# A hand-ordered ViT block on one core: another order in the first slots of each quad, in the late slot and in the prologue

## The chip, the cores and the metric

One core of a Trainium2 chip runs the whole kernel. The metric is the device time of one execution in microseconds: 439.48 us is the median of three runs (438.77 to 441.93). The engines meant below are TensorE (PE; its weight loads are PEld), VectorE (DVE), ScalarE (ACT), GpSimd (POOL) and the DMA queue of SyncE (SP). Each executes its own list in order and waits on semaphores for the others.

## The reference

A batch of 32 images (64x64x3) is cut into patches of 8, 16 and 32 pixels; each patch becomes a token of 192 numbers, and a class token goes in front, so that an image has T = 85 tokens. One transformer block follows:

```
h = concat(cls, patches @ W + b for the three patch sizes)      # 32 x 85 x 192
x = layernorm(h); q, k, v = x @ Wq, x @ Wk, x @ Wv              # 8 heads, 64 / 64 / 96 wide
scores = (q/8 + r_w_bias) k^T + relative_shift((q/8 + r_r_bias) r_k^T)
h = h + softmax(scores) v @ Wo + bo
h = h + gelu(layernorm(h) @ W_in^T + b_in) @ W_out
```

## The kernel before, in words

The images are worked on in eight **quads** of four (NQ = 8, G = 4), 340 token rows each, which make three tiles of 114, 114 and 112 rows. A quad has eight **slots** (HALVES): slot k carries image k // 2 and half k % 2 of its heads through the softmax. A fixed table, PLAN (PLAN_FIRST for quad 0, PLAN_LAST for quad 7), says which dense items an engine does in part 0, 1 or 2 of a slot; every engine walks the same table in the same order, so that the table sets each engine's program. The items are: "xt" (transposes of the normalized x, for the next quad), "qk" 0 to 7 (eight chunks of q and k of the next quad, q in even and k in odd items), "v" 0 to 2, "wo" 0 to 2 (output projection tiles of the quad before), "norm2", "x2t", "up", "down" (the feed-forward part of the quad before).

Around the items each slot has the attention steps. On PE: `weighted_values` (values of an image, three slots late), `rel` (a band of relative scores), `content` (scores), `probs_transpose` (four transposes into pt_ps, two slots late; in even slots ahead of the dense items, by `probs_ahead`). On DVE: the band's bias add (arena_r<-work_ps), sums and reciprocals of the probabilities, the scores' add (st_sb), maximum and shift. ACT takes exponentials and copies out of PSUM. In quads 1 to 7 slot 4 ends without exponentials: the GELU table is loaded there, "up" follows in slot 5, and the exponentials of slots 4 and 5 come after it (GELU_AT).

The products need float32 and run as five passes on split operands: w_hi, w_lo and x_hi, x_lo for the first 128 input rows, w_bhi, w_blo and x_b for the other 64. ACT rounds x_hi out of the transposes, DVE subtracts to get x_lo and the low half of x_b. PE takes PSUM work banks in a fixed rotation (`BANK_OF`, `take`); in quads 1 to 7 "xt", "qk", "v" and "rel" share the two banks PRE_BANKS, and "wo", "x2t", "up" and "down" the two POST_BANKS. "xt" takes both its banks at once.

A band goes through DRAM: DVE writes it to a ring of two buffers (raw_sb), SP stores it with four DMAs and, when they have landed, loads it skewed with two DMAs (`skew`). DVE may overwrite a buffer only when its store has landed (`rel` in the DVE program, first line). SP also moves the values into their layout with twelve DMAs for a quad (`move_values`). After the patch products, the PROLOGUE list fills the pipeline for quad 0.

Of the kernel before, what the change touches and what calls it, by code (L numbers as in the profile page):

```python
# [260 lines left out]
def build(nc, ins, out):  # L261
    with ExitStack() as ctx:
# [209 lines left out]
        def _(sp):  # L472
# [31 lines left out]
            def move_values(q, par):  # L504

                wait(sp, ot_full, (q - 1) * G)
                if q == 1:
                    sp.wait_ge(w_split, 6)
# [806 lines left out]
```

## Time and profile before

| | us |
|---|---|
| runs | 438.77, 439.48, 441.93 |
| profiled execution | 441.45 |
| its span, first to last instruction | 439.3 |
| PE busy | 407.6 |
| DVE busy | 264.2 |
| ACT busy | 176.8 |
| POOL busy | 91.7 |

The profiled execution lies 1.97 us over the median of the runs, and 2.15 us of its time lie outside its span. Busy time of PE holds the modelled ends of pipelined matmuls; where two starts are compared below, their distance is what a step takes out of PE's time. The middle quads repeat almost to the hundredth: 46.0 us each.

### The profile page before, as it was taken

To read this page: it belongs to the slowest core of one execution; us is meant where nothing else is said; L and a number is where in the kernel's file an instruction comes from. 1 tells how busy PE (TensorE), PEld (TensorE's weight loads), DVE (VectorE), ACT (ScalarE), POOL (GpSimd) and SP (SyncE) were. 2 spreads that over 40 slices of the span, in tenths; PEclk is the share of its full clock that TensorE was granted. 3 is DMA by queue.
4 is the path that set the end of the run, shared out by engine and by line. 5 is a ranking of instruction groups with operands and counts; after the bars stand their busy time and mean duration, and the time that the engine had idled before them with its cause. 6 is when DMAs were issued, how large, how long until landed. Compare 5 with 4: busy or idle time off the path is not lost.

```text
span 439.3 us, 12462 instructions
## 1 busy us (share of the span) xinstructions
PE 407.6 (93%) x5040; PEld 373.3 (85%) x5040; DVE 264.2 (60%) x684; ACT 176.8 (40%) x360; POOL 91.7 (21%) x124
## 2 busy tenths in 40 slices
PE   7999987979998999899989998999999998979977
PEld 3998876969988899889988998999889998869876
DVE  1136567575758766685848574857486756782421
ACT  0113531433373336433653356233824373245332
POOL 3041532220212122210312131202221212221110
PEclk9999995868999999999999999999999999968999
DMA  7977645342443233431453154305432344310000
GB/s 248 388 211 235 199 108 131 86 118 74 107 100 93 62 70 99 106 87 35 108 117 79 40 126 101 96 23 127 94 85 54 81 102 99 78 32 1 26 1 25
DMA packets 43689, 44.49 MB, mean 101 GB/s; under 512 B 27008, under 2 KB 35728, under 8 KB 43632
## 3 DMA queue, kind: packets, MB, share of 16 engines
q1 hardware_dynamic: 42144, 42.72, 37.2%
q10 hardware_dynamic: 1456, 0.95, 0.8%
q8 instruction: 40, 0.66, 0.6%
q14 instruction: 17, 0.14, 0.1%
q0 software_dynamic: 32, 0.02, 0.1%
HBM read 20.11 MB, written 15.23 MB: 80 GB/s over the span
## 4 chain that ended last, share of the span: by engine, by line
PE 52%; issue 26%; DVE 7%; POOL 6%; DMA 3%; SPq 3%; ACT 2%; POOLq 0%; DVEq 0%; ACTq 0%
PE work_ps L890 10%; PE work_ps L848 9%; PE work_ps L736 8%; PE ot_ps L834 4%; PE work_ps L694 4%; PE pt_ps L816 3%; PE work_ps L750 3%; POOL arena_p L625 3%; PE work_ps L762 3%; PE s_ps L804 2%; POOL h_bo L601 2%; DVE arena_r L1142 2%; PE work_ps L760 2%; PE work_ps L876 2%; DMA arena_r<-in_pix 2%
## 5 line engine op out<-in xcount | busy, mean ns | idle before, releaser
L625 POOL TENSOR_TENSOR arena_p<-arena_p,precip 85x340 f32<-85x340 f32 x64 | 48.0, 750 | 243.4 <-DVE precip L1176 243.4
L967 ACT ACTIVATE arena_p<-shifted 85x340 f32<-85x340 f32 x64 | 30.4, 485 | 82.4 <-DVE shifted L1165 82.3
L1174 DVE TENSOR_REDUCE psums<-arena_p 85x4 f32<-85x340 f32 x64 | 31.4, 490 | 48.3 <-ACT arena_p L967 48.3
L1142 DVE TENSOR_TENSOR arena_r<-work_ps,rel_bias 106x508 f32<-106x508 f32 x64 | 40.8, 681 | 27.8 <-PE work_ps L762 23.4
L848 PE MATMUL work_ps<-w_o,arena_o 128*114 128x192 f32 (+1 forms) x288 | 52.1, 336 | 1.6 <-ACT arena_o L985 1.6
L976 ACT COPY arena_p<-pt_ps 85x340 f32<-85x340 f32 x64 | 27.9, 436 | 58.7 <-PE pt_ps L816 58.6
L890 PE MATMUL work_ps<-w_out,hid 128*114 128x192 f32 (+1 forms) x288 | 50.2, 328 | 0.6 <-ACT hid L998 0.6
L848 PEld LDWEIGHTS work_ps<-w_o,arena_o 128*114 128x114 f32 (+1 forms) x288 | 47.8, 183 | 2.1 <-issue 1.9
L890 PEld LDWEIGHTS work_ps<-w_out,hid 128*114 128x114 f32 (+1 forms) x288 | 46.0, 178 | 0.9 <-issue 0.8
L816 PE MATMUL pt_ps<-ident,arena_p 85*85 85x85 f32 x256 | 33.0, 253 | 8.6 <-POOL arena_p L625 7.1
L760 PE MATMUL work_ps<-p_sb,q_sb 64*64 64x127 f32 x512 | 36.2, 280 | 3.0 <-ACT q_sb L949 2.6
L816 PEld LDWEIGHTS pt_ps<-ident,arena_p 85*85 85x85 f32 x256 | 28.2, 161 | 12.6 <-POOL arena_p L625 8.9
L834 PE MATMUL ot_ps<-arena_p,arena_v 85*32 85x85 f32 x1536 | 36.3, 243 | 2.4 <-ACT arena_p L976 1.6
L834 PEld LDWEIGHTS ot_ps<-arena_p,arena_v 85*32 85x32 f32 x1536 | 29.8, 112 | 8.7 <-issue 6.4
L762 PE MATMUL work_ps<-p_sb,q_sb 64*42 64x127 f32 x512 | 35.6, 279 | 0.0
L1165 DVE TENSOR_TENSOR shifted<-st_sb,smax 85x340 f32<-85x340 f32 x64 | 34.2, 534 | 2.2
L760 PEld LDWEIGHTS work_ps<-p_sb,q_sb 64*64 64x64 f32 x512 | 28.4, 136 | 7.5 <-issue 3.7
L998 ACT ACTIVATE hid<-work_ps,b_in 128x340 f32<-128x340 f32 (+2 forms) x54 | 27.6, 511 | 16.2 <-PE work_ps L876 15.7
L1163 DVE TENSOR_REDUCE smax<-st_sb 85x4 f32<-85x340 f32 x64 | 31.6, 494 | 0.4
L1155 DVE TENSOR_TENSOR st_sb<-s_ps,arena_r 85x340 f32<-85x340 f32 x64 | 29.6, 503 | 2.1 <-DMA arena_r<-r_scratch 2.1
L958 ACT COPY v_tiles<-work_ps 114x384 f32<-114x384 f32 (+1 forms) x48 | 22.2, 474 | 19.1 <-PE work_ps L750 19.1
L1133 DVE COPY k_sb<-work_ps 128x340 f32<-128x340 f32 x32 | 16.1, 504 | 20.7 <-PE work_ps L736 20.7
(117 smaller groups left out, 832.9 us busy)
## 6 DMA issues: line engine op xcount, KB each, us to landing
r_scratch<-arena_r SPq DMA_DIRECT2D x64, 127.0 KB
arena_r<-r_scratch SPq DMA_DIRECT2D x32, 212.5 KB
arena_v<-v_tiles SPq DMA_DIRECT2D x16, 240.0 KB
arena_v<-in_w SPq DMA_DIRECT2D x4, 576.0 KB, 10.7
arena_v<-v_tiles SPq DMA_DIRECT2D x16, 144.0 KB
arena_r<-in_pix SPq DMA_DIRECT2D x2, 768.0 KB, 7.6
r_scratch<-arena_r SPq DMA_DIRECT2D x32, 43.7 KB
out_h<-y_sb SPq DMA_DIRECT2D x16, 85.5 KB
```

The lines of the kernel that those rows point to most:

```text
L625: nc.gpsimd.tensor_tensor(probn[:, buf], prob[:, buf], precip[:, buf].unsqueeze(2).to_broadcast([T, HH, T]), ALU.mult).then_inc(probn_done, 1)
L736: last = nc.tensor.matmul(bank[:, 0:NT], w[:, c:c + 128], x[:, :], start=(p == 0), stop=(p == len(passes_of) - 1))
L760: nc.tensor.matmul(banks[half][0:LATE_AT, w:w + RW], early(rows, hh), p_sb[rows, hh, T - EARLY_T:T - EARLY_T + RW], start=True, stop=True)
L762: yield half, nc.tensor.matmul(banks[half][LATE_AT:LATE_AT + LATE_T, w:w + RW], late(rows, hh), p_sb[rows, hh, 0:RW], start=True, stop=True)
L816: last = nc.tensor.transpose(pt_ps[0:T, hh * T:(hh + 1) * T], probn[:, buf, hh, :], ident[0:T, 0:T])
L834: last = nc.tensor.matmul(ot_ps[row:row + 32, c * T:(c + 1) * T], v_sb[0:T, par, img, 2 * hh + half, v0:v0 + 32], pt_sb[:, buf, hh, :], st ...
L848: last = nc.tensor.matmul(bank[0:rows, 0:D], ot_sb[:, c, t0:t0 + rows], w_o[:, c, :], start=(c == 0), stop=(c == OC - 1))
L890: last = nc.tensor.matmul(bank[0:rows, 0:D], hid[:, m, t0:t0 + rows], w_out[:, m, :], start=(m == 0), stop=(m == MH - 1))
L1142: nc.vector.tensor_tensor(raw_sb[0:LATE_AT + LATE_T, n % RAW_RING, :, half, :], ps[0:LATE_AT + LATE_T, 0:HH * RW].rearrange("p (h w) -> p ...
L1163: nc.vector.reduce_max(smax[:, half], st_sb[:, half], AX.X).then_inc(max_done, 1)
L1165: nc.vector.tensor_tensor(shifted[:, half], st_sb[:, half], smax[:, half].unsqueeze(2).to_broadcast([T, HH, T]), ALU.subtract).then_inc(sh ...
L1174: nc.vector.reduce_sum(psums[:, buf], prob[:, buf], AX.X).then_inc(sum_done, 1)
```

## The change

Nine things are edited together; the amount of computation stays the same, except in the tail.

1. Quads 1 to 6, slots 0 to 2: "wo" 0 stands ahead of "xt", "wo" 1 moves from slot 2 to slot 1 ahead of "qk" 0, and "qk" 5, 6 and 7 move later, the last two to slot 2.
2. Slot 6 of quads 1 to 6 does its probability transposes behind "down" 0, no longer ahead of it (`probs_ahead`).
3. "qk" and "up" take the passes on x_hi first, and their first chunk waits for x_hi alone, then for x_lo at pass 2 and for x_b at pass 3.
4. PROLOGUE does the band of image 1 ahead of the values.
5. SP's prologue stores both first bands at once, loads both, and moves the values of tiles 0 and 1 before the third band's store and those of tile 2 behind it. The semaphore raw_wr becomes one for each of the two buffers.
6. The first loads: w1 and the first quarter of the pixels stand ahead of the bias, and the pixels come in four loads, each waited for by its own patch tile.
7. In quad 7 "down" 1 moves from slot 7 to the tail, and the tail's order is new: "wo" 1, "down" 1, "wo" 2, "down" 2.
8. The last quad's feed-forward is one part of 340 columns, not two of 228 and 112.
9. The last quad's residual rows are written to xn instead of h1.

```diff
 PLAN = {
-    (0, 0): [("xt", 0)],
-    (0, 1): [("wo", 0)],
-    (1, 0): [("qk", 0), ("qk", 1), ("qk", 2)],
-    (1, 1): [("qk", 3), ("qk", 4), ("qk", 5)],
-    (1, 2): [("qk", 6), ("qk", 7)],
-    (2, 0): [("wo", 1)],
+    (0, 0): [("wo", 0)],
+    (0, 1): [("xt", 0)],
+    (1, 0): [("wo", 1), ("qk", 0), ("qk", 1)],
+    (1, 1): [("qk", 2), ("qk", 3), ("qk", 4)],
+    (1, 2): [("qk", 5)],
+    (2, 0): [("qk", 6), ("qk", 7)],
...
-TAIL = [("down", NQ - 2, 2), ("wo", NQ - 1, 1), ("wo", NQ - 1, 2), ("x2t", NQ - 1, 0)]
+TAIL = [("wo", NQ - 1, 1), ("down", NQ - 2, 1), ("wo", NQ - 1, 2), ("down", NQ - 2, 2), ("x2t", NQ - 1, 0)]
 TAIL += [("up", NQ - 1, m) for m in range(MH)]
-TAIL += [("down", NQ - 1, 0), ("x2t", NQ - 1, 1)]
-TAIL += [("up", NQ - 1, MH + m) for m in range(MH)]
-TAIL += [("down", NQ - 1, 1), ("down", NQ - 1, 2)]
+TAIL += [("down", NQ - 1, j) for j in range(len(TILES))]
...
-PROLOGUE = ([("qk", 0, m) for m in range(2 * QM)] + [("rel", 0, 0)] + [("v", 0, j) for j in range(len(TILES))]
-            + [("xt", 1, 0), ("rel", 0, 1)])
+PROLOGUE = ([("qk", 0, m) for m in range(2 * QM)] + [("rel", 0, 0), ("rel", 0, 1)]
+            + [("v", 0, j) for j in range(len(TILES))] + [("xt", 1, 0)])
...
-    return slot % 2 == 0 and not edge(q)
+    return slot % 2 == 0 and not edge(q) and slot != GELU_AT[q] + 1
...
+            sp.dma_start(w_tok1, ins["w1"]).then_inc(ld["w1"], 16)
+            sp.dma_start(pix[:, 0], ins["pix"][:, 0]).then_inc(ld["pix0"], 16)
             sp.dma_start(b_tok[:, :, :], ins["b_tok"]).then_inc(ld["btok"], 16)
-            sp.dma_start(w_tok1, ins["w1"]).then_inc(ld["w1"], 16)
-            for part in range(2):
-                subs = slice(2 * part, 2 * part + 2)
-                sp.dma_start(pix[:, subs], ins["pix"][:, subs]).then_inc(ld[f"pix{part}"], 16)
+            for sub in range(1, SUB):
+                sp.dma_start(pix[:, sub], ins["pix"][:, sub]).then_inc(ld[f"pix{sub}"], 16)
...
-            skew(0, 0)
-            move_values(0, 0)
-            skew(0, 1)
+            store_band(0, 0)
+            store_band(0, 1)
+            load_band(0, 0)
+            load_band(0, 1)
+            move_values(0, 0, (0, 1))
+            store_band(0, 2)
+            move_values(0, 0, (2,))
+            load_band(0, 2)
+            skew(0, 3)
...
-                passes_of = [(w_hi, x_hi), (w_hi, x_lo), (w_lo, x_hi), (w_bhi, x_b), (w_blo, x_b)]
+                passes_of = [(w_hi, x_hi), (w_lo, x_hi), (w_hi, x_lo), (w_bhi, x_b), (w_blo, x_b)]
                 for p, (w, x) in enumerate(passes_of):
-                    if i == 0 and p in (0, 3):
-                        evacuated(pe, "xt", q, 0, p // 3)
+                    if i == 0 and p == 0:
+                        pe.wait_ge(x_hi_done, 2 * q + 1)
+                    if i == 0 and p in (2, 3):
+                        evacuated(pe, "xt", q, 0, p - 2)
...
             def tail(q, par):
                 weighted_values(lagged(q, par, 0, LAG_VALUES))
                 probs_transpose(lagged(q, par, 0, LAG_PROBS))
-                for kind, quad, n in TAIL[:2]:
+                for kind, quad, n in TAIL[:1]:
                     work[kind](quad, quad % 2, n)
                 probs_transpose(lagged(q, par, 1, LAG_PROBS))
                 weighted_values(lagged(q, par, 2, LAG_VALUES))
-                for kind, quad, n in TAIL[2:]:
+                for kind, quad, n in TAIL[1:]:
```

PE, slots 0 and 1 of a middle quad, before (ident,xn is "xt", w_o is "wo", x_hi,w_hi is the first pass of a "qk" chunk; only the first chunk is shown):

```order
L804 MATMUL s_ps<-k_sb,q_sb 85x85 x8
L816 MATMUL pt_ps<-ident,arena_p 85x85 x4
L723 MATMUL work_ps<-ident,xn 128x114 x2
L723 MATMUL work_ps<-ident,xn 128x112
L723 MATMUL work_ps<-ident,xn 64x114 x2
L723 MATMUL work_ps<-ident,xn 64x112
L848 MATMUL work_ps<-w_o,arena_o 114x192 x6
L736 MATMUL work_ps<-x_hi,w_hi 128x340
L736 MATMUL work_ps<-x_lo,w_hi 128x340
L736 MATMUL work_ps<-x_hi,w_lo 128x340
```

The same place now:

```order
L817 MATMUL s_ps<-k_sb,q_sb 85x85 x8
L829 MATMUL pt_ps<-ident,arena_p 85x85 x4
L861 MATMUL work_ps<-w_o,arena_o 114x192 x6
L734 MATMUL work_ps<-ident,xn 128x114 x2
L734 MATMUL work_ps<-ident,xn 128x112
L734 MATMUL work_ps<-ident,xn 64x114 x2
L734 MATMUL work_ps<-ident,xn 64x112
L861 MATMUL work_ps<-w_o,arena_o 114x192 x6
L749 MATMUL work_ps<-x_hi,w_hi 128x340
L749 MATMUL work_ps<-x_hi,w_lo 128x340
L749 MATMUL work_ps<-x_lo,w_hi 128x340
```

One projection tile now stands between the transposes of the probabilities and those of x, and a second one between those of x and the first chunk.

DVE, the same slot, before, from the band's add to the next sums:

```order
L1142 TENSOR_TENSOR arena_r<-work_ps,rel_bias 106x4x127 x2
L1174 TENSOR_REDUCE psums<-arena_p 85x4
L1176 RECIPROCAL precip<-psums 85x4
L1155 TENSOR_TENSOR st_sb<-s_ps,arena_r 85x340 x2
L1125 TENSOR_TENSOR x_lo<-work_ps,x_hi 128x340
L1125 TENSOR_TENSOR x_b<-work_ps,x_b 64x340
L1163 TENSOR_REDUCE smax<-st_sb 85x4
L1165 TENSOR_TENSOR shifted<-st_sb,smax 85x340
L1183 TENSOR_TENSOR h<-work_ps,h_bo 114x192
L1186 BN_STATS ln_stats<-h 114x6
```

And now:

```order
L1149 TENSOR_TENSOR arena_r<-work_ps,rel_bias 106x4x127 x2
L1181 TENSOR_REDUCE psums<-arena_p 85x4
L1183 RECIPROCAL precip<-psums 85x4
L1162 TENSOR_TENSOR st_sb<-s_ps,arena_r 85x340 x2
L1190 TENSOR_TENSOR h<-work_ps,h_bo 114x192
L1193 BN_STATS ln_stats<-h 114x6
L1170 TENSOR_REDUCE smax<-st_sb 85x4
L1172 TENSOR_TENSOR shifted<-st_sb,smax 85x340
L1132 TENSOR_TENSOR x_lo<-work_ps,x_hi 128x340
L1132 TENSOR_TENSOR x_b<-work_ps,x_b 64x340
```

The two subtractions that the first chunk needs stand behind four instructions that were behind them.

SP, the start of quad 0, before (r_scratch<-arena_r stores a band, arena_r<-r_scratch loads it, arena_v<-v_tiles moves values):

```order
L525 DMA r_scratch<-arena_r 10x1016
L531 DMA arena_r<-r_scratch 80x8x85
L531 DMA arena_r<-r_scratch 5x8x85
L513 DMA arena_v<-v_tiles 80x768
...
L513 DMA arena_v<-v_tiles 5x768
L523 DMA r_scratch<-arena_r 32x1016
L523 DMA r_scratch<-arena_r 11x1016
```

And now:

```order
L521 DMA r_scratch<-arena_r 10x1016
L519 DMA r_scratch<-arena_r 32x1016
...
L531 DMA arena_r<-r_scratch 80x8x85
L531 DMA arena_r<-r_scratch 5x8x85
L531 DMA arena_r<-r_scratch 80x8x85
L531 DMA arena_r<-r_scratch 5x8x85
L509 DMA arena_v<-v_tiles 80x768
```

The second band's store and load stand ahead of the twelve moves of values.

## Rows read from the trace of the kernel before

**Rows 1.** The page: busy time by engine; granted clock in 40 slices of 11 us.

```profile
PE 407.6 (93%) x5040; PEld 373.3 (85%) x5040; DVE 264.2 (60%) x684; ACT 176.8 (40%) x360; POOL 91.7 (21%) x124
PEclk9999995868999999999999999999999999968999
```

**Rows 2.** Timeline of PE, quads 2 and 3: start, length, instruction, idle before.

```profile
167.72 0.84 PE L804 MATMUL s_ps<-k_sb,q_sb 64*85 64x85 f32 x16
168.49 0.53 PE L816 MATMUL pt_ps<-ident,arena_p 85*85 85x85 f32 x4
168.86 0.76 PE L861 MATMUL work_ps<-ident,x 114*128 114x114 f32 x6
...
178.60 0.84 PE L804 MATMUL s_ps<-k_sb,q_sb 64*85 64x85 f32 x16
180.63 0.53 PE L816 MATMUL pt_ps<-ident,arena_p 85*85 85x85 f32 x4 [1.19 <-POOL arena_p L625]
...
190.12 0.53 PE L816 MATMUL pt_ps<-ident,arena_p 85*85 85x85 f32 x4
190.95 0.78 PE L723 MATMUL work_ps<-ident,xn 114*128 114x114 f32 x6 [0.30 <-DVE arena_r L1142]
191.57 2.12 PE L848 MATMUL work_ps<-w_o,arena_o 128*114 128x192 f32 x12
193.39 0.45 PE L736 MATMUL work_ps<-x_hi,w_hi 128*128 128x340 f32 x1
```

**Rows 3.** Timeline of DVE in slot 0 of quad 3.

```profile
189.53 1.28 DVE L1142 TENSOR_TENSOR arena_r<-work_ps,rel_bias 106x508 f32<-106x508 f32 x2 [0.90 <-PE work_ps L762]
...
191.36 0.93 DVE L1155 TENSOR_TENSOR st_sb<-s_ps,arena_r 85x340 f32<-85x340 f32 x2
192.21 0.50 DVE L1125 TENSOR_TENSOR x_lo<-work_ps,x_hi 128x340 fp32r<-128x340 f32 x1
...
193.27 0.50 DVE L1163 TENSOR_REDUCE smax<-st_sb 85x4 f32<-85x340 f32 x1
...
194.24 0.35 DVE L1183 TENSOR_TENSOR h<-work_ps,h_bo 114x192 f32<-114x192 f32 x1
194.62 0.36 DVE L1186 BATCH_NORM_STATS2 ln_stats<-h 114x6 f32<-114x192 f32 x1
```

**Rows 4.** Timeline of SP's queue in quad 0: start, length of the issuing, DMAs.

```profile
48.46 0.72 SPq L523 DMA_DIRECT2D r_scratch<-arena_r  x2
...
52.55 8.49 SPq L513 DMA_DIRECT2D arena_v<-v_tiles  x12
61.14 0.79 SPq L523 DMA_DIRECT2D r_scratch<-arena_r  x2
```

**Rows 5.** Timeline of all engines in quad 0, slots 2 to 4.

```profile
65.22 1.28 DVE L1142 TENSOR_TENSOR arena_r<-work_ps,rel_bias 106x508 f32<-106x508 f32 x2 [2.57 <-DMA r_scratch<-arena_r]
...
68.10 0.93 DVE L1155 TENSOR_TENSOR st_sb<-s_ps,arena_r 85x340 f32<-85x340 f32 x2 [0.98 <-DMA arena_r<-r_scratch]
...
71.50 0.44 PE L760 MATMUL work_ps<-p_sb,q_sb 64*64 64x127 f32 x1 [2.63 <-ACT q_sb L949]
```

**Rows 6.** Busy time by stretch, quad 0: stretch, length, engines, granted clock, DMA share, GB/s.

```profile
72.00:80.00 8.00, 8.00 (x103) 7.12 (x97) 4.63 (x11) 1.56 (x3) 1.25 (x2) 0.50 0.38 96
```

**Rows 7.** Timeline of PE: the first patch tile of 16 pixels; the first transposes of quad 1.

```profile
10.97 1.21 PE L694 MATMUL work_ps<-k_sb,arena_r 128*128 128x192 f32 x6 [1.30 <-DMA arena_r<-in_pix]
...
95.94 1.37 PE L723 MATMUL work_ps<-ident,xn 114*128 114x114 f32 x6 [1.38 <-DVE arena_r L1142]
```

**Rows 8.** Busy time of line 876 ("up") alone: a middle quad, the tail's two parts.

```profile
217.20:222.60 5.40, 5.27 (x30) 4.62 (x30) 1.00 0.32 83
421.90:425.70 3.80, 3.61 (x30) 3.45 (x30) 1.00 0.00 0
429.20:432.65 3.45, 3.36 (x30) 3.39 (x30) 1.00 0.10 28
```

**Rows 9.** Timeline of ACT in the tail: the copy of an image's weighted values.

```profile
411.88 0.56 ACT L985 COPY arena_o<-ot_ps 128x510 f32<-128x510 f32 x1
```

More of the change, by code:

```diff
@@ L343, in build @@
         h1 = sb("h1", [128, 3, D])
+        rows1 = [h1] * (NQ - 1) + [xn]
         ln2_stats = sb("ln2_stats", [128, 3, 6])
@@ L389, in build @@
         rel_bias_done = sem("rel_bias_done")
-        raw_wr = sem("raw_wr")
+        raw_wr = [sem(f"raw_wr{r}") for r in range(RAW_RING)]
         rel_ld = [sem(f"rel_ld{r}") for r in range(REL_RING)]
@@ L502, in load_quad, with move_values @@
                                  h_rows[q * NT + t0:q * NT + t0 + rows, :]).then_inc(h_ld[par], 16)
[L504 to L508, printed above, removed]
+            def move_values(q, par, tiles):
+                if tiles[0] == 0:
+                    wait(sp, ot_full, (q - 1) * G)
+                    if q == 1:
+                        sp.wait_ge(w_split, 6)
                 for move, (j, rows, img, tokens) in enumerate(V_MOVES):
+                    if j not in tiles:
+                        continue
                     if move == 0 or V_MOVES[move - 1][0] < j:
@@ L567, in _ @@
                 if q + 1 < NQ:
-                    move_values(q + 1, (q + 1) % 2)
+                    move_values(q + 1, (q + 1) % 2, range(len(TILES)))
                     skew(q + 1, 0)
@@ L863, in x2t, with up @@
                     last.then_inc(full, 1)
-            def up(q, par, n):
-                part, m = divmod(n, MH)
-                cols = columns(*tile_parts(q)[part])
+            def up(q, par, m):
                 c = WIN + m * 128
-                bank, full = take("up", q, n)
+                bank, full = take("up", q, m)
                 if m == 0:
                     pe.wait_ge(w_split, 6)
-                passes_of = [(w_hi, x2_hi), (w_hi, x2_lo), (w_lo, x2_hi), (w_bhi, x2_b), (w_blo, x2_b)]
+                passes_of = [(w_hi, x2_hi), (w_lo, x2_hi), (w_hi, x2_lo), (w_bhi, x2_b), (w_blo, x2_b)]
                 for i, (w, x) in enumerate(passes_of):
-                    if m == 0 and i in (0, 3):
-                        evacuated(pe, "x2t", q, part, i // 3)
-                    last = nc.tensor.matmul(bank[:, cols], w[:, c:c + 128], x[:, cols], start=(i == 0),
+                    if m == 0 and i == 0:
+                        pe.wait_ge(x2_hi_done, 2 * q + 1)
+                    if m == 0 and i in (2, 3):
+                        evacuated(pe, "x2t", q, 0, i - 2)
+                    last = nc.tensor.matmul(bank[:, 0:NT], w[:, c:c + 128], x[:, :], start=(i == 0),
                                             stop=(i == len(passes_of) - 1))
@@ L884, in down @@
                     pe.wait_ge(ld["out"], 16)
-                for part, (a, _) in enumerate(tile_parts(q)):
-                    if j == a:
-                        for m in range(MH):
-                            evacuated(pe, "up", q, part * MH + m)
+                if j == 0:
+                    for m in range(MH):
+                        evacuated(pe, "up", q, m)
                 for m in range(MH):
@@ L986, in outputs_copy, with x2t, up @@
                                ot_ps[:, 0:OC * T].rearrange("p (c t) -> p c t", c=OC)).then_inc(ot_evac, 1)
-            def x2t(q, par, part):
-                cols = columns(*tile_parts(q)[part])
+            def x2t(q, par, _):
                 for k, (rows, dst) in enumerate(((KA, x2_hi), (KB, x2_b))):
-                    ps, _ = filled(act, "x2t", q, part, k)
-                    nc.scalar.copy(dst[0:rows, cols], ps[0:rows, cols]).then_inc(x2_hi_done, 1)
-            def up(q, par, n):
-                part, m = divmod(n, MH)
-                cols = columns(*tile_parts(q)[part])
-                ps, free = filled(act, "up", q, n)
-                nc.scalar.activation(hid[:, m, cols], ps[:, cols], ACT.Gelu, bias=b_in[:, m:m + 1]).then_inc(free, 1)
+                    ps, _ = filled(act, "x2t", q, 0, k)
+                    nc.scalar.copy(dst[0:rows, :], ps[0:rows, 0:NT]).then_inc(x2_hi_done, 1)
+            def up(q, par, m):
+                ps, free = filled(act, "up", q, m)
+                nc.scalar.activation(hid[:, m, :], ps[:, 0:NT], ACT.Gelu, bias=b_in[:, m:m + 1]).then_inc(free, 1)
             def gelu_table():
@@ L1029, in tail @@
                         probs_copy(lagged(q, par, slot, LAG_PROBS))
-                for kind, quad, n in TAIL[2:]:
+                for kind, quad, n in TAIL:
                     if kind in work:
```

61 lines of the change are left out of this document (30 added, 31 removed).

## The prediction

> **What bounds the kernel now.** I read the page first, by engine and by slice, then the timeline of PE in a middle quad, then the timeline of the engine that ends each of PE's waits. The page has PE at 407.6 of 439.3 us and the next engine, DVE, at 264.2 [rows 1]. So PE's list sets the time: whatever delays PE counts whole, whatever another engine does counts only where PE waits for it. The clock line shows where PE itself is slowed: it is at 9 nearly everywhere and falls in slice 6 (65.9 to 76.9 us), slice 8 (87.9 to 98.8) and slice 35 (384 to 395). In the fall of slice 6 PE is busy for 8.00 of 8.00 us at a granted clock of 0.50 [rows 6], which is the lower of its two levels, 1.2 of 2.4 GHz: work for 4 us takes 8. In a middle quad the clock stays up, and PE waits in two places that repeat. In slot 6 the transposes of the probabilities wait 1.19 us for POOL; in slot 0 the transposes of x wait 0.30 us for the band's add on DVE [rows 2].
>
> How much a wait takes is better read from distances between starts. Content to probability transposes is 0.77 us in slot 4, where nothing waits, and 2.03 in slot 6: the wait takes 1.26. The probability transposes take 0.37 in slot 4 and 0.83 in slot 0, ahead of "xt": 0.46 [rows 2]. PE's busy times overlap each other, so the idle figures understate: five quads of them give 5 x (1.19 + 0.30) = 7.45 us, distances give 5 x (1.26 + 0.46) = 8.6. I take the distances. (The Trainium skill, "Perfetto Trace Analysis", section Identifying the Most-Contended Engine, says that a matmul busy share is a poor measure of headroom, because pipelined instructions look smaller in the trace. Going by it one would take the larger sum, by the busy figures the smaller.)
>
> **The change part by part.** Gains are summed against the profiled execution, 441.45 us (439.3 of span and 2.15 around it), which is 1.97 over the median of the runs; the same gain is then taken off the median.
>
> *First loads.* PE waits 1.30 us for pixels at the first tile of 16-pixel patches [rows 7]. The pixels now come in four loads, each awaited by its own tile, and the bias no longer stands ahead. The gain lies between 0 (another load of the start ends last) and 1.30; I take 1.2, because that first tile now needs one load of a quarter less than half the bytes ahead of it.
>
> *Quad 0.* SP stores the first band at 48.46, spends 8.49 us on issuing twelve moves of values from 52.55, and only then stores the second band, at 61.14 [rows 4]. DVE waits 2.57 us for a store to land before its next band, then 0.98 for a load, and PE's next band stands at 71.50 after 2.63 us of waiting for ACT's copy of q, which is behind the same chain [rows 5]. With the second store some 10 us earlier both DMA waits go, 2.57 + 0.98 = 3.55, and PE's band comes about 3.6 earlier. The moves of values start later by two stores and two loads, at some 0.8 us each of issuing [rows 4], and the values are needed only by the weighted values of three slots later; that costs nothing, as long as the moves of tile 2, now behind a third store, are not late. If they are, the gain is eaten by at most the length of half the moves, 4.2. I take 3.6. ACT's part of the wait, about 2 us, stays, and I take it that the clock still falls.
>
> *Quad 1, slot 0.* "xt" waits 1.38 us for the band's add [rows 7]; the projection tile that now stands ahead of it is 1.82 us of PE's time by starts (191.57 to 193.39) [rows 2] and covers the wait. With the same surplus of distance over idle as above (0.46 - 0.30) this is 1.5. Bounds: below nothing, 2.6 lost, if the first chunk then waits for DVE as DVE waits for a store [rows 5]; 1.5 above.
>
> *Slot 0 of quads 2 to 6, slot 6 of quads 1 to 5.* In slot 6 "down" 0 now stands ahead of the transposes; it is a projection of the same kind and longer than 1.26 us, so the wait for POOL is covered. Behind it the next link is the weighted values, whose data are a slot older. In slot 0 the first projection tile covers the 0.46. What is late next is the first "qk" chunk: its x_lo and x_b stand behind the scores' add, the projection's add with its statistics, the maximum and the shift. DVE ends its wait at 189.53 and was free 0.90 earlier, at 188.63 [rows 3]. What follows on DVE is from the same rows. PE's band is not delayed by the transposes any more, but the add can begin only when the bands are there, so it starts at 188.65 at the earliest and at about 189.5 at the latest. The scores' add starts 1.83 us behind it (189.53 to 191.36) and with the two subtractions takes 1.91 (191.36 to 193.27); the subtractions alone are 1.06 (192.21 to 193.27), so the add is 0.85; maximum and shift are 0.97 (193.27 to 194.24), add and statistics about 0.7 (0.35 + 0.36). So x_lo is done about 1.83 + 0.85 + 0.7 + 0.97 + 0.5 = 4.85 after the start of the band's add, and x_b at 5.4: 193.5 and 194.05 at the earliest. On PE the first projection tile starts 0.37 behind 190.12 less the 1.26 that is gone, about 189.2; with two tiles at 1.82 and "xt" at 0.62 (190.95 to 191.57) the first chunk starts at 193.5, takes two passes on x_hi at some 0.18 each (an "up" pass of the same shape: 5.27 / 30 [rows 8]), and wants x_lo at 193.85 and x_b at 194.05. It just fits at the early end; at the late end PE waits 0.9. I take the early end, since the row shows DVE idle there, and keep 0.9 x 5 = 4.5 as the bound. Sum: 5 x 1.72 = 8.6.
>
> *Slot 6 of quad 6.* The same 1.26, of which I take 1.0, since quad 7 follows another table.
>
> *Tail.* "up" in two parts is busy for 3.61 + 3.36 = 6.97 us, in one part in a middle quad 5.27 [rows 8]: 1.7 gained. The second "wo" tile now comes right behind the copy of the last weighted values (411.88 and 0.56 long [rows 9]) instead of behind a "down" tile; PE's wait there lies between 0 and the 2.63 that it waits for ACT elsewhere [rows 5], against which stands that the chain transposes, copy, "up" is started once, not twice. I take 0.5 for the balance: 1.2 gained. Bounds: 1.7 gained; 4 - 1.7 = 2.3 lost, if the clock falls.
>
> *At nothing:* the order of passes (the same five weight loads and matmuls; it only puts x_lo later), the two semaphores for raw_sb, xn for h1. The first is covered by the two passes on x_hi; without them it is the wait for x_lo priced above.
>
> Sum: 1.2 + 3.6 + 1.5 + 8.6 + 1.0 + 1.2 = 17.1. 441.45 - 17.1 = 424.35 for an execution like the profiled one, 439.48 - 17.1 = 422.4 off the median; I say **422**.
>
> **The rivals.** *The clock stays up in quad 0.* The three falls follow waits in quads 0 and 1 and a gelu stretch late. With two of the waits gone the fall of slice 6 may not happen: 4 us more, 418. Against it: ACT's part of the wait at 71.50 remains. Chance 0.22.
>
> *A smaller gain.* The new order in quad 1 brings its wait back and the clock falls again (4 more), the tail gives nothing (1.2), and x_lo is late by half the bound (2.3): 422 + 7.5 = 429.5, say 430. For it: the walk above has no slack. Chance 0.22.
>
> *Nothing much.* The moves of values are late and eat the 3.6, the tail gives nothing (1.2), and the steady 8.6 is given back at x_b: 422 + 13.4, about 436. That is the case in which the reorder does not do what it says: PE's wait only moves from "xt" to "qk". Chance 0.06.
>
> *Slower.* A single mechanism: the first chunk of each quad waits for DVE's subtractions long enough for the clock to fall, six times. Each fall costs 4 us [rows 6], and the steady gain is gone: 422 + 24 + 8.6 = 455. It decides if x_lo comes over 2 us after PE wants it, as in the 2.63-us wait behind which the clock is at 0.50 [rows 5, 6]; the walk gives 0 to 0.9. The 1.19-us wait that now stands in each quad left the clock at 9 in the middle slices [rows 1, 2]. Chance 0.05. (The Trainium skill, "TensorE: Matmul & The Clock Gate", section HAM oscillation — how this bites in real kernels, tells of a loop in which a wait in every tile throttled the engine anew in every tile. By that rule the time would be this rival's; the trace so far speaks against it, with a wait in every quad and no fall.)
>
> **How the numbers follow.** The forecast has 0.45. The range must leave out no more than 0.2: 412 to 432 holds the forecast, the clock's rival with 4 to 6 us beyond for a second fall that stays away (418 - 4 = 414) and 2 less for the spread that the three runs show, and the smaller gain with the same 2 more; what is out is the 0.11 of the last two and the edges of the others. A measurement of this kernel tells 1% from no change: faster is under 435.1, slower over 443.9. Faster holds the first three, 0.89; same 0.06; slower 0.05.
>
> **What the profile of the changed kernel would show.** Slot 6: the transposes of probabilities without a wait for POOL. Slot 0: "xt" without a wait for DVE, and the first "qk" chunk's third pass with a wait under 0.3 us; over 0.9 and the walk was wrong. A middle quad of 44.3 us, not 46.0. Quad 0: DVE's waits for DMA gone, PE's band near 67, the clock falling once more or not. The start: no wait at the first 16-pixel tile. The tail: one group of "up" near 5.3 us, and a wait at "wo" 1 of under 2.6. Wrong would make it, above all, a band's add that is late on DVE in every quad, or a clock that falls in other places than now.

## The result and the profile after

The changed kernel takes 424.21 us (median of four runs, 422.08 to 425.56) against 440.71 for the kernel before (four runs, 438.77 to 443.11): 0.962 of it, with an interval of 0.957 to 0.967. That is 422.8 us off the median that the prediction started from, where it said 422. The profiled execution takes 425.56 with a span of 423.6, 15.7 us less than the span before. It is the longest of its four, so a second execution with a profile stands beside it (e10, span 424.3, the longest of its six). Of two variants below, e6 and e7, the profiled execution is a slow one, 1.5 and 2.2% above the fastest of its kernel, and only its five middle quads are used.

Busy time by engine and the granted clock (40 slices of 10.6 us) of the changed kernel, against [rows 1]:

```profile
PE 403.1 (95%) x5010; PEld 369.4 (87%) x5010; DVE 263.5 (62%) x682; ACT 175.4 (41%) x352; POOL 91.8 (22%) x124
PEclk9997998789999999999999999999999999989899
```

PE is still the bound. Counted from 0 as in the prediction, the clock is low before in slices 6 to 9, 35 and 36, and now in slices 3, 6 to 8, 35 and 37. The falls of slices 3 and 37 are new.

To see where the time went I cut the span at PE's bands of relative scores, which stand in every second slot. The cuts are the starts of the bands of slot 2 of quad 0, slot 4 of quad 1, slot 0 of quad 2 and slot 0 of quad 7:

| stretch | before | after | after, second | the prediction's terms |
|---|---|---|---|---|
| start to quad 0, slot 2 | 60.00 | 62.31 | 60.72 | -1.2 |
| to quad 1, slot 4 | 60.23 | 52.96 | 54.29 | -3.6 - 1.5 |
| to quad 2, slot 0 | 22.06 | 20.73 | 20.74 | -1.26 (slot 6 of quad 1) |
| to quad 7, slot 0 (five quads) | 229.13 | 219.97 | 220.00 | -2.3 - 5.04 - 1.0 |
| to the end | 67.88 | 67.63 | 68.55 | -1.2 |

The third and the fourth row together are the repeating part: 10.49 us gained where 9.6 was forecast. (Slot 0's wait stands behind its band, so the third row holds one slot 6 and the fourth five slots 0, 5 x 0.46 = 2.3, and five slots 6.) The second row gained more than its 5.1. The first lost, and the last gained 0.25 at most.

PE in slot 6 of quad 2 and slot 0 of quad 3 (start, length, instruction, idle before), against [rows 2]:

```profile
171.69 0.84 PE L817 MATMUL s_ps<-k_sb,q_sb 64*85 64x85 f32 x16
172.46 2.21 PE L900 MATMUL work_ps<-w_out,hid 128*114 128x192 f32 x12
174.50 0.47 PE L829 MATMUL pt_ps<-ident,arena_p 85*85 85x85 f32 x4
...
181.97 0.53 PE L829 MATMUL pt_ps<-ident,arena_p 85*85 85x85 f32 x4
182.34 2.14 PE L861 MATMUL work_ps<-w_o,arena_o 128*114 128x192 f32 x12
184.32 0.75 PE L734 MATMUL work_ps<-ident,xn 114*128 114x114 f32 x6
184.91 2.12 PE L861 MATMUL work_ps<-w_o,arena_o 128*114 128x192 f32 x12
186.76 0.43 PE L749 MATMUL work_ps<-x_hi,w_hi 128*128 128x340 f32 x1
187.03 0.32 PE L749 MATMUL work_ps<-x_hi,w_lo 128*128 128x340 f32 x1
187.18 0.32 PE L749 MATMUL work_ps<-x_lo,w_hi 128*128 128x340 f32 x1
187.34 0.38 PE L749 MATMUL work_ps<-x_b,w_bhi 128*128 128x340 f32 x1
```

No row shows a wait any more. The "down" tile covers POOL in slot 6, one projection tile covers the band's add in slot 0, and the other covers DVE's subtractions. The same slot on DVE, against [rows 3], shows by how little:

```profile
181.64 1.27 DVE L1149 TENSOR_TENSOR arena_r<-work_ps,rel_bias 106x508 f32<-106x508 f32 x2
...
183.46 0.93 DVE L1162 TENSOR_TENSOR st_sb<-s_ps,arena_r 85x340 f32<-85x340 f32 x2
184.59 0.36 DVE L1190 TENSOR_TENSOR h<-work_ps,h_bo 114x192 f32<-114x192 f32 x1 [0.20 <-PE work_ps L861]
...
186.21 0.50 DVE L1132 TENSOR_TENSOR x_lo<-work_ps,x_hi 128x340 fp32r<-128x340 f32 x1
186.74 0.51 DVE L1132 TENSOR_TENSOR x_b<-work_ps,x_b 64x340 fp32r<-64x340 f32 x1
```

x_lo is done at 186.71, 0.05 us before the chunk starts; x_b at 187.25, 0.09 before its pass. The 0.47 us from x_lo to its own pass are no reserve. In quads 1 to 6 the first chunk takes the PSUM bank that holds the first transposes of x (`BANK_OF`), and the instruction that frees it is DVE's subtraction for x_lo. So the chunk's first pass waits for x_lo as well, whatever the order of the passes, and edit 3 moves no wait there. In quad 1, where PE does wait (the row at 98.05 below), its first pass starts 0.05 us behind x_lo too:

```profile
97.50 0.50 DVE L1132 TENSOR_TENSOR x_lo<-work_ps,x_hi 128x340 fp32r<-128x340 f32 x1
```

PE and DVE reach the chunk level with each other; a wait that is left there is too short to be read from these rows.

In quad 0, first SP, then DVE, against [rows 4, 5]:

```profile
51.63 0.85 SPq L519 DMA_DIRECT2D r_scratch<-arena_r  x2
...
53.35 0.72 SPq L519 DMA_DIRECT2D r_scratch<-arena_r  x2
...
57.62 5.69 SPq L509 DMA_DIRECT2D arena_v<-v_tiles  x8
```

```profile
65.14 1.27 DVE L1149 TENSOR_TENSOR arena_r<-work_ps,rel_bias 106x508 f32<-106x508 f32 x2
...
66.97 0.51 DVE L1162 TENSOR_TENSOR st_sb<-s_ps,arena_r 85x340 f32<-85x340 f32 x1
```

The second store is issued at 53.35, not 61.14, and both of DVE's waits for DMA in quad 0 are gone. What stays is PE's wait for ACT's copy of q, and in quad 1 a new one for x_lo:

```profile
70.36 0.29 PE L773 MATMUL work_ps<-p_sb,q_sb 64*64 64x127 f32 x1 [1.91 <-ACT q_sb L959]
...
98.05 0.42 PE L749 MATMUL work_ps<-x_hi,w_hi 128*128 128x340 f32 x1 [1.19 <-DVE x_lo L1132]
```

The two stretches that missed, the start (DVE, then PE) and the tail (ACT, then PE):

```profile
34.38 0.36 DVE L1122 BATCH_NORM_STATS2 ln_stats<-h_in 114x6 f32<-114x192 f32 x1 [1.24 <-DMA h_in<-h_scratch]
36.53 0.38 PE L717 MATMUL pt_ps<-x,y_sb 32*128 32x169 f32 x1 [1.83 <-DVE arena_p L1098]
...
393.25 1.28 ACT L1009 ACT_TABLE_LOAD   x1
394.65 0.56 ACT L995 COPY arena_o<-ot_ps 128x510 f32<-128x510 f32 x1
395.36 0.39 PE L861 MATMUL work_ps<-w_o,arena_o 128*114 128x192 f32 x1 [2.01 <-ACT arena_o L995]
```

Behind both PE works at the lower clock (windows: stretch, length, busy time of PE, PEld, DVE, ACT, POOL, granted clock, DMA share, GB/s):

```profile
38.00:42.00 4.00, 4.00 (x41) 3.17 (x41) 1.67 (x4) 1.32 (x3) 0.00 (x0) 0.50 0.83 262
...
396.00:399.00 3.00, 3.00 (x12) 2.91 (x11) 0.00 (x0) 0.00 (x0) 0.00 (x0) 0.50 0.00 0
```

The wait at the first 16-pixel tile [rows 7] is gone and the patch products end earlier: the last three tiles start at 32.59, not 33.79. But the products on the windows wait for the last tiles' bias adds, these stand on DVE behind the statistics of quad 0, and the statistics wait for the token rows that come back through DRAM: 34.38, where before they started at 34.27. So the gain became a longer wait, and the clock fell behind it.

### The profile page after: what moved, and what is told of

The parts are those of the page before. It is cut to its first block, busy times and chain, and to the rows that moved or that the text cites. A ratio compares the mean times of both kernels' runs of the same rounds, so it can differ in the third digit from the quotient of the medians.

```text
span 423.6 us, 12387 instructions
## 1 busy us (share of the span) xinstructions
PE 403.1 (95%) x5010; PEld 369.4 (87%) x5010; DVE 263.5 (62%) x682; ACT 175.4 (41%) x352; POOL 91.8 (22%) x124
## 4 chain that ended last, share of the span: by engine, by line
PE 86%; DVE 6%; DMA 3%; ACT 2%; issue 2%; SPq 1%; ACTq 0%; POOLq 0%; POOL 0%; DVEq 0%
PE work_ps L749 12%; PE work_ps L900 11%; PE work_ps L861 10%; PE work_ps L763 10%; PE work_ps L887 10%; PE ot_ps L847 7%; PE s_ps L817 5%; PE pt_ps L829 5%; PE work_ps L775 4%; PE work_ps L705 3%; PE work_ps L773 3%; PE pt_ps L676 2%; PE work_ps L734 1%; DVE shifted L1172 1%; PE work_ps L872 1%
## 5 line engine op out<-in xcount | busy, mean ns | idle before, releaser
L861 PE MATMUL work_ps<-w_o,arena_o 128*114 128x192 f32 (+1 forms) x288 | 52.7, 334 | 2.8 <-ACT arena_o L995 2.8
L900 PE MATMUL work_ps<-w_out,hid 128*114 128x192 f32 (+1 forms) x288 | 51.5, 330 | 0.7 <-ACT hid L1005 0.7
L829 PE MATMUL pt_ps<-ident,arena_p 85*85 85x85 f32 x256 | 32.0, 248 | 1.5 <-ACT arena_p L986 1.3
L1005 ACT ACTIVATE hid<-work_ps,b_in 128x340 f32<-128x340 f32 x48 | 26.1, 544 | 13.7 <-PE work_ps L887 13.7
L959 ACT ACTIVATE q_sb<-work_ps,rw_bias 128x340 f32<-128x340 f32 x32 | 17.4, 543 | 28.9 <-PE work_ps L749 28.9
```

What stands on the lines that cost most here:

```text
L829: last = nc.tensor.transpose(pt_ps[0:T, hh * T:(hh + 1) * T], probn[:, buf, hh, :], ident[0:T, 0:T])
L861: last = nc.tensor.matmul(bank[0:rows, 0:D], ot_sb[:, c, t0:t0 + rows], w_o[:, c, :], start=(c == 0), stop=(c == OC - 1))
L900: last = nc.tensor.matmul(bank[0:rows, 0:D], hid[:, m, t0:t0 + rows], w_out[:, m, :], start=(m == 0), stop=(m == MH - 1))
```

## The experiments

The runs of one kernel lie some 2 to 6 us apart, and longer ones have a lower mean clock (last section), so small effects are read from stretches of one execution and large ones from the ratios.

| kernel | ratio to before (interval) | span | to quad 0 slot 2 | to quad 1 slot 4 | five quads | to the end |
|---|---|---|---|---|---|---|
| changed, again (e10) | 0.955 (0.950 to 0.960) | 424.3 | 60.72 | 54.29 | 220.00 | 68.55 |
| e1, old loads | 0.959 (0.954 to 0.964) | 419.2 | 59.91 | 49.99 | 220.05 | 68.51 |
| e2, filler | 0.957 (0.952 to 0.962) | 424.6 | 59.64 | 54.07 | 219.96 | 70.19 |
| e3, tail exchanged | 0.951 (0.946 to 0.956) | 419.0 | 60.49 | 52.71 | 219.94 | 65.12 |
| e4, edit 2 alone | 0.983 (0.978 to 0.988) | 432.4 | 61.22 | 58.24 | 224.13 | 68.09 |
| e5, old prologue | 0.973 (0.968 to 0.977) | 429.1 | 62.81 | 57.98 | 219.96 | 67.62 |
| e6, edit 1 alone | 0.991 (0.987 to 0.995) | | | | 226.11 | |
| e7, old tail | 0.954 (0.948 to 0.960) | | | | 219.91 | |
| e8, filler and tail | 0.949 (0.945 to 0.954) | 418.6 | 59.05 | 54.07 | 219.95 | 64.79 |
| e9, old passes | 0.956 (0.951 to 0.961) | 419.4 | 60.15 | 50.02 | 219.92 | 68.54 |
| e11, e8 and early chunks | 0.940 (0.935 to 0.945) | 416.2 | 58.95 | 51.45 | 220.05 | 65.02 |

**The steady part: edit 2 alone, edit 1 alone.**

```diff
-    return slot % 2 == 0 and not edge(q)
+    return slot % 2 == 0 and not edge(q) and slot != GELU_AT[q] + 1
```

> The kernel before with edit 2 alone: slot 6 of quads 1 to 6 does its probability transposes behind the down tile. Theory A: each of the six waits of 1.19 us for POOL goes, and 1.26 to 1.3 us with it (in the changed kernel the band of relative scores behind slot 6 is 1.2 to 1.4 us nearer in each quad): 6 x 1.28 = 7.7 us, span about 431.6 against 439.3. Rival B: the down tile only takes the place of the wait, and the transposes of x or the values behind it wait instead, so that less than half is left: 435.5 or more.

> The kernel before with edit 1 alone (projection tiles ahead of the transposes of x and of the first chunk). The five middle quads take 229.1 us before, 220.0 in the changed kernel, 224.1 with edit 2 alone, which is 1.0 us a quad where its wait was worth 1.28, since the transposes of x then wait 0.54 for DVE, not 0.30. Theory A: edit 1 takes away the 0.46 us of slot 0 and something of ACT's bank wait, some 0.55 a quad: 226.4; and the two edits are worth more together (9.2) than apart (5.0 + 2.7), because each wait hides part of the other. Rival B: with slot 6 unchanged the first chunk then waits for x_lo, which is in the first two passes here, and nothing is gained: 229.

(e6 is the kernel before with only the PLAN lines of the diff.) Edit 2 alone takes the five quads from 229.13 to 224.13: 5.00 gained. Edit 1 alone: 226.11, 3.02 gained. Together 9.16, so 1.14 more than the sum. Where it hides is seen in PE's rows of quads 2 and 3, first of e4, then of e6:

```profile
188.06 0.29 PE L723 MATMUL work_ps<-ident,xn 114*128 114x114 f32 x1 [0.54 <-DVE arena_r L1142]
```

```profile
180.28 0.30 PE L816 MATMUL pt_ps<-ident,arena_p 85*85 85x85 f32 x1 [1.19 <-POOL arena_p L625]
```

With edit 2 alone PE reaches "xt" earlier while DVE does not, and the wait there grows from 0.30 to 0.54: 0.24 in each of five quads is 1.2 us given back. With edit 1 alone POOL's wait stands as before. Theory A holds for both, though e4's span is 0.8 us over it; rival B of each falls.

**The passes.**

```diff
-                passes_of = [(w_hi, x_hi), (w_lo, x_hi), (w_hi, x_lo), (w_bhi, x_b), (w_blo, x_b)]
+                passes_of = [(w_hi, x_hi), (w_hi, x_lo), (w_lo, x_hi), (w_bhi, x_b), (w_blo, x_b)]
...
-                    if i == 0 and p == 0:
-                        pe.wait_ge(x_hi_done, 2 * q + 1)
-                    if i == 0 and p in (2, 3):
-                        evacuated(pe, "xt", q, 0, p - 2)
+                    if i == 0 and p in (0, 3):
+                        evacuated(pe, "xt", q, 0, p // 3)
```

> The changed kernel with edit 3 taken back for the q and k chunks: the pass on x_lo is again the second, and the first chunk waits for x_lo ahead of its first pass. In a middle quad x_lo is done at 186.71 and the first chunk starts at 186.76 in the changed kernel, x_b is done at 187.25 and its pass starts at 187.34. Theory A: the edit costs and gains next to nothing in the middle quads, since x_lo is done when the chunk starts: five quads in 220.0 to 220.4 us (219.95 with the edit). Rival B: x_lo is on the edge, and each chunk starts later by x_lo's half microsecond: 222 to 223.

219.92 us: the order of the passes costs nothing and gains nothing in the middle quads. The bank named above accounts for that: in either order the chunk can't start before x_lo is done.

**Quad 0.** e5 puts back the old PROLOGUE list and SP's old order; the semaphore for each buffer stays.

> The changed kernel with edits 4 and 5 taken back (order of the PROLOGUE list and of SP's first bands and moves). From the band of slot 2 of quad 0 to that of slot 4 of quad 1 the kernel before takes 60.2 us, the changed kernel 53.0 (50.0 to 54.1 in the variants so far). Theory A: the two waits of DVE for the second band's store and load (2.57 and 0.98) come back, and the clock is low for longer behind them: this stretch is again 58 to 61 us, the span about 429. Rival B: the gain there comes from the new order of quad 1's first slots alone: the stretch stays at 53 to 55, the span within 1 us of 423.6.

The stretch to slot 4 of quad 1 takes 57.98 again, and DVE's waits are back:

```profile
68.24 1.28 DVE L1142 TENSOR_TENSOR arena_r<-work_ps,rel_bias 106x508 f32<-106x508 f32 x2 [2.80 <-DMA r_scratch<-arena_r]
...
71.39 0.93 DVE L1155 TENSOR_TENSOR st_sb<-s_ps,arena_r 85x340 f32<-85x340 f32 x2 [1.25 <-DMA arena_r<-r_scratch]
```

The ratio, 0.973 against 0.962 and 0.955, puts edits 4 and 5 at some 5 to 8 us of 440. That is more than the 3.6 forecast. The waits are priced about right: DVE's are 4.05 us here and 3.55 in the kernel before, and PE waits 2.25 and 2.89 us in this quad where 1.91 is left in the changed kernel. The rest goes with the clock, low from 70 to 84 us here and from 71.5 to 78.5 in the changed kernel.

**The start.**

```diff
-            sp.dma_start(w_tok1, ins["w1"]).then_inc(ld["w1"], 16)
-            sp.dma_start(pix[:, 0], ins["pix"][:, 0]).then_inc(ld["pix0"], 16)
             sp.dma_start(b_tok[:, :, :], ins["b_tok"]).then_inc(ld["btok"], 16)
-            for sub in range(1, SUB):
-                sp.dma_start(pix[:, sub], ins["pix"][:, sub]).then_inc(ld[f"pix{sub}"], 16)
+            sp.dma_start(w_tok1, ins["w1"]).then_inc(ld["w1"], 16)
+            for part in range(2):
+                subs = slice(2 * part, 2 * part + 2)
+                sp.dma_start(pix[:, subs], ins["pix"][:, subs]).then_inc(ld[f"pix{part}"], 16)
...
```

> The changed kernel with edit 6 taken back: bias ahead of w1 and of the pixels, the pixels in two loads. Theory A: the earlier patch products gained nothing, because the windowed keys wait for the last patch tiles' bias adds, which stand on DVE behind the statistics of quad 0, and these wait for a load through DRAM that came no earlier (34.27 us before, 34.38 after); the 1.83 us that PE idles there let its clock fall to 0.50 from 37.7 to 44.3 us, a loss of some 2.3 us. Then the wait is again about 0.5 us, the clock stays at 1.00 there, the content of slot 0 comes about 2.3 us earlier than 58.22, and the span is about 421.3 us, not 423.6. Rival B: the clock falls there because of the new order behind it (two bands in a row): then the 1.3-us wait at the first 16-pixel tile comes back, the clock still falls, and the span is 423.6 to 424.9.

```diff
+            keep_streaming(2)
             windowed_keys()
```

> The changed kernel with two more of the 128x512 filler products on zeros, which the start already has, put between the last patch tile and the windowed keys; nothing that the output needs is changed. They take about 1.7 us of PE's time, inside its wait of 1.83. Theory A (the idle time itself lets the clock fall): the clock stays at 1.00 between 36 and 46 us, the windowed keys start at 36.5 as now, and the span is about 421.3. Rival B (the fall has another cause): no difference, 423.6. Rival C (the filler is late and delays the windowed keys): 0.5 to 1 us slower.

With the old loads the windows' products start at 36.73 after a wait of 1.22 us, with the new ones at 36.53: edit 6 is worth next to nothing there. In the profiled e1 the clock stayed up and slot 2 came at 59.91, not 62.31; its median, 424.63, is no better than the changed kernel's. Of theory A the clock came, the wait of 0.5 us did not. With the filler the wait is gone from the trace and the clock stays up, first e2, then e11, which has it too:

```profile
38.00:42.00 4.00, 3.92 (x53) 3.41 (x52) 2.89 (x7) 1.87 (x5) 0.00 (x0) 1.00 0.83 257
```

```profile
38.00:42.00 4.00, 4.00 (x52) 3.83 (x42) 2.81 (x5) 1.47 (x4) 0.00 (x0) 1.00 0.96 311
```

Slot 2 of quad 0 comes at 59.64, 59.05 and 58.95 in the three executions with the filler, and at 62.31, 60.72, 60.49 and 60.15 in the four with the new loads and PROLOGUE list without it: 1.7 us between the means. Not all of that is the clock, as e9 at 60.15 had no fall there. Work in the idle time kept the clock up: it fell in none of these three, and in four of the five with the new loads and no filler (e5 is the fifth). That the new loads themselves bring the fall is not shown. It came in none of the three with the old loads, but e9 has the new ones, waits 1.76 us and keeps its clock, and e4 with the old ones waits 1.79 and keeps it too. e2's span is 424.6, not the 421.3 of its theory A, as its end took 70.19. In the medians e2 (0.957) can't be told from the changed kernel (0.962 and 0.955).

**The tail.** e7 puts back edits 7 to 9 and the old passes of "up"; e3 exchanges two items:

> The changed kernel with edits 7, 8 and 9 taken back and the passes of up in the old order: the last quad's feed-forward in two parts, down tile 1 of quad 6 in slot 7, the old order of the tail. From the band of slot 0 of quad 7 to the end the kernel before takes 67.9 us, the changed kernel 67.6, its variants with the same tail 68.5 and 70.2. Theory A: the shorter up (5.27 for 6.97) is given back by the wait of the projection tile behind ACT's copy, 2.01 us with the clock low behind it: 67 to 68.5 here, no difference from the changed kernel, span 423 to 424.5. Rival B: the tail gained its 1.2 us and another stretch hid it: 69 us here, span about 425.

```diff
-TAIL = [("wo", NQ - 1, 1), ("down", NQ - 2, 1), ("wo", NQ - 1, 2), ("down", NQ - 2, 2), ("x2t", NQ - 1, 0)]
+TAIL = [("down", NQ - 2, 1), ("wo", NQ - 1, 1), ("wo", NQ - 1, 2), ("down", NQ - 2, 2), ("x2t", NQ - 1, 0)]
...
-                for kind, quad, n in TAIL[:1]:
+                for kind, quad, n in TAIL[:2]:
...
-                for kind, quad, n in TAIL[1:]:
+                for kind, quad, n in TAIL[2:]:
```

> The changed kernel with the tail's first two items exchanged: the down tile 1 of quad 6 ahead of the projection tile 1 of quad 7, both ahead of the next transposes. Theory A: the 2.01-us wait of that projection tile for ACT's copy of the weighted values (behind the load of the gelu table) is covered by the down tile (about 1.97 us), and the clock, which falls to 0.50 from 395.9 to 399.3 behind that wait, stays up (1.7 us); the next projection tile loses its cover and waits about 0.8. Gain 2.0 + 1.7 - 0.8, about 2.9: span 420.7. Rival B: the clock falls for other waits of the tail all the same: gain about 1.2, span 422.4. Rival C: the copy of the third image's values comes later too and the tail gains nothing: 423.6.

The old tail takes 67.88 and 68.09 us in two executions (the kernel before and e4), the new one 67.63, 68.55, 68.51, 70.19, 67.62 and 68.54 in six: no gain. e7's ratio, 0.954, is not above that of the changed kernel either. So the new tail gained nothing that these runs can tell, and the stretch varies by itself: an earlier fall, ahead of the tail, lasts from 3.4 to 10.2 us in these executions. The tail's "up" did get shorter, as the window on line 887 shows beside [rows 8]:

```profile
408.60:414.40 5.80, 5.43 (x30) 4.69 (x30) 1.00 0.05 15
```

The wait of 2.01 us behind ACT's table load took it, and the clock falls behind that wait in all six. With the "down" tile put into the wait, the end takes 65.12, 64.79 and 65.02 in e3, e8 and e11, 3.5 us less on the mean. PE in the tail of e3 and its clock there:

```profile
391.32 2.14 PE L900 MATMUL work_ps<-w_out,hid 128*114 128x192 f32 x12
393.50 2.18 PE L861 MATMUL work_ps<-w_o,arena_o 128*114 128x192 f32 x12
...
392.00:396.00 4.00, 3.94 (x25) 3.50 (x24) 0.77 (x3) 1.67 (x4) 0.75 (x1) 1.00 0.08 22
```

**A faster version.**

> The changed kernel with both additions: two filler products ahead of the windowed keys, and down tile 1 ahead of projection tile 1 in the tail. Theory A: the prologue to the band of slot 2 of quad 0 takes 59.6 us as with the filler alone (62.3 without), the end from the band of slot 0 of quad 7 takes 65.1 as with the tail's exchange alone (67.6 without): span 423.6 - 2.7 - 2.5 = 418.4, median 419 to 421. Rival B: where the clock falls is a matter of each execution, and the filler only lets it fall elsewhere: median no better than with the exchange alone, 0.951 of the kernel before.

e8 takes 419.88 us, 0.949. The tail's exchange alone had 0.951, so the filler's 1.7 us show in the stretch and not in the ratio. e11 also moves chunks 6 and 7 of quad 0's PLAN_FIRST from slot 3 to slot 2:

```diff
-    (2, 0): [("qk", 4), ("qk", 5)],
-    (3, 0): [("qk", 6), ("qk", 7)],
+    (2, 0): [("qk", 4), ("qk", 5), ("qk", 6), ("qk", 7)],
```

> The kernel with the filler and the exchanged tail (span 418.6), and chunks 6 and 7 of quad 1 moved from slot 3 to slot 2 of quad 0. Theory A: PE's wait of 1.91 us at the band of slot 4 is for ACT's copy of chunk 6, which stands behind the exponentials of slot 2, and these behind DVE; with the chunk in slot 2 its copy stands ahead of them, the wait goes (1.9), and the clock, low from 68 to 75 us behind it, may stay up (up to 3.5 more): span 413 to 417. Rival B: DVE is the limit in quad 0 (busy from 61.3 to 69.3 us without a gap in the changed kernel), and PE waits at its next need of DVE instead: span 418 to 419.

416.73 us (415.30 to 419.33), 0.940 with an interval of 0.935 to 0.945: faster than both kernels. PE's wait for q is gone, and the transposes ahead of it wait 0.62 for ACT instead:

```profile
65.28 0.50 PE L828 MATMUL pt_ps<-ident,arena_p 85*85 85x85 f32 x4 [0.62 <-ACT arena_p L986]
65.71 0.32 PE L772 MATMUL work_ps<-p_sb,q_sb 64*64 64x127 f32 x1
```

The second execution of the changed kernel:

> The changed kernel once more, beside these variants. Theory: five quads in 219.95 us again, the clock low in the prologue behind the wait of the windowed keys (about 36 to 43 us) and in the tail behind the projection tile; median between 0.955 and 0.965 of the kernel before. Rival: the clock stays up in one of the two, and the span is 420 to 421.

It fell in both places again. It also shows what quad 1 is bound by. Its band of slot 0 comes 3.2 us earlier than in the first (85.31 and 88.47), since its clock was low for a shorter time at the start and in quad 0, and then "xt" waits for DVE:

```profile
91.85 0.29 PE L734 MATMUL work_ps<-ident,xn 114*128 114x114 f32 x1 [2.24 <-DVE arena_r L1149]
```

The first chunk follows at 96.46, only 1.6 us ahead of the first execution's 98.05. So half of what the clock gave back was lost to a wait that the lower clock had hidden.

## Why the prediction came out as it did

The time is 2.2 us over the forecast of 422, and 0.8 by the ratio, but three of its terms missed, and that the sum came so close is in part luck: the clock, for which the sum has no term, made up for them. The mean granted clock is 0.961 in the profiled execution before and 0.971 after. By that PE worked at the lower level for some 34 us before (2 x 0.039 x 439.3) and 25 us after; at half the clock the difference is worth up to 5 of the 15.7 us gained, as an estimate. The repeating part is 10.5 of them. The start, quad 0, quad 1 and the tail, 7.5 us in the forecast, make up the other 5.2, no more than the clock may have given.

- **First loads, 1.2 gained: wrong.** The step that failed is the choice between the ends 0 and 1.30. The tile's own wait went, as said; what ends last at the start is the load of the token rows through DRAM, so the windows' products start at 36.53 instead of 36.45. The stretch lost 2.3 and 0.7 us in two executions, with a fall of the clock that the prediction did not have; it had named a clock that falls in other places as a sign of being wrong. That the term could be 0 was in its bounds; that a gain at one wait can lengthen the next and cost more was not.
- **Quad 0, 3.6: right.** The waits for DMA went and ACT's stayed, 1.91. The moves of values were not late. PE's band of slot 4 comes 8.05 us behind that of slot 2, no longer 11.50. One reading was off: the clock was already low when PE waited 2.63 us for the band at 71.50. Its fall follows a wait of 2.06 us for DVE, which is gone too (PE before, then the window with its clock):

```profile
65.96 0.43 PE L736 MATMUL work_ps<-x_hi,w_hi 128*128 128x340 f32 x1 [2.06 <-DVE arena_r L1142]
...
68.00:71.00 3.00, 0.87 (x4) 0.65 (x4) 2.31 (x6) 0.56 (x2) 0.00 (x0) 0.50 0.34 68
```

- **Quad 1, 1.5: missed.** The step that failed is that the projection tile covers the wait. Before, PE waits 1.38 us there. Now it waits 1.19 in the first execution, all at the chunk, and 2.24 at "xt" and 1.88 at the chunk in the second: 0.2 gained and 2.7 lost, the latter just outside the bound of 2.6. Behind both stands DVE's wait for a band's store, 1.24 us before, 1.00 and 2.41 now, which no edit takes out of quad 1. In the second execution:

```profile
90.42 0.69 DVE L1149 TENSOR_TENSOR arena_r<-work_ps,rel_bias 106x508 f32<-106x508 f32 x1 [2.41 <-DMA r_scratch<-arena_r]
```

The stretch of quads 0 and 1 gained 7.3 and 5.9 us all the same. Before, after and after a second time (windows as above):

```profile
60.00:120.23 60.23, 52.84 (x673) 47.99 (x672) 39.77 (x97) 20.41 (x45) 11.65 (x16) 0.80 0.42 103
62.31:115.27 52.96, 48.53 (x674) 44.04 (x673) 39.58 (x97) 20.33 (x45) 11.66 (x16) 0.90 0.45 112
60.72:115.02 54.30, 46.96 (x675) 42.76 (x674) 39.57 (x97) 20.09 (x45) 11.65 (x16) 0.94 0.44 110
```

PE is idle there for 7.39, 4.43 and 7.34 us (length less busy time). So in the second execution the waits only moved from quad 0 to quad 1, and the whole gain is PE's shorter busy time at a higher clock, 0.94 for 0.80. e5, with the old prologue, has 0.85 in this stretch, and all executions with the new one have 0.90 to 1.00: what edits 4 and 5 are worth is in good part this clock.

- **Steady cycles, 8.6, and the last slot 6, 1.0: right, 10.5 measured.** Slot 6 gave 1.26 on the mean of six, as forecast, and slot 0 0.58 for 0.46 (10.49 less 6 x 1.26, by five): the bands of slot 0 of two neighbouring middle quads are now 44.2 us apart, not 46.0. Even the larger sum, by distances between starts, was a little low; that by idle time, 7.45, was low by more, as 9.23 was measured for it. The Trainium skill (Perfetto Trace Analysis, section Identifying the Most-Contended Engine) calls matmul busy time a poor measure of how close a kernel is to its limit. The trace agrees in so far as idle time, which is what busy time leaves, priced the waits too low.
- **The walk on DVE: right in its times, wrong in what the chunk waits for.** It put x_lo 4.85 us after the start of the band's add and x_b 5.4; they came after 5.07 and 5.61. It gave the chunk two passes on x_hi, 0.35 us, before it wants x_lo. There is no such reserve, as the bank of the first pass is free only with x_lo. The walk's own times for the two, 193.5 and 193.5, were a tie without it, and a tie is what came.
- **The order of passes, at nothing: right, for another reason.** It was to be covered by the passes on x_hi; it moves no wait in the first place.
- **Tail, 1.2 gained: not found.** The terms were 1.7 for "up" (1.54 measured) less 0.5 for the wait. The wait is the mis-sized one: 2.01, and behind it the clock falls, which stood only in the bounds.
- **The rival that was slower** needed the clock to fall in every quad. No execution shows a fall between slot 0 of quad 2 and slot 0 of quad 7. By the Trainium skill's rule (TensorE: Matmul & The Clock Gate, section HAM oscillation — how this bites in real kernels) a wait in every tile lowers the clock in every tile; its loop has longer waits than any here. The 1.19 us in each quad of e6 left the clock at 1.00, so the trace does not bear that out for waits of this size.

## What to carry to other kernels

Where PE is the bound, price a wait by the distance between starts with and without it, and price two waits of one loop together: taken away alone, one gives part of its gain to the next. A wait at the edge of the program (start, first and last pass) can be worth more than its length, by the clock behind it: 2.01 us in the tail were worth 3.5. Such waits are filled first, with work that is due anyway or with products that nobody reads. Before moving loads ahead, look for what ends last behind the stretch, here a trip through DRAM that neither order of loads shortened. Before reordering the passes of an item, look for what frees the bank that it writes to: its first pass waits for that in any order.

## What was not expected of the hardware

The same wait does not always lower the clock. PE's wait for q in quad 0 is 1.91 or 1.92 us in seven executions; behind it the clock fell to 0.50 in five and stayed at 1.00 in e1 and e9. The clock of e1 behind it (69 to 73 us) is the second window below, the first is its start:

```profile
38.00:42.00 4.00, 3.93 (x52) 3.50 (x52) 2.89 (x7) 1.77 (x5) 0.00 (x0) 1.00 0.85 260
69.00:73.00 4.00, 4.00 (x83) 3.77 (x80) 3.93 (x9) 1.72 (x4) 0.75 (x1) 1.00 0.37 91
```

e1 and e9 have spans of 419.2 and 419.4, with a stretch to slot 4 of quad 1 of 50.0 us where the others take 52.7 to 54.3. Where the clock fell it stayed low for 3.4 us (e3, e10) or for 6.8 (the changed kernel, e2, e8). What decides it was not found. Differences of this size are the scatter between executions of one kernel, and the record has the clock going with them: the four executions of the changed kernel have spans of 423.6, 422.9, 421.7 and 420.2 us at mean granted clocks of 0.971, 0.976, 0.976 and 0.979. That it is this one fall which sets them apart is not shown.
